# A macaron block on one core: scores of the first 64 queries made in the projection phase, table and gate loads placed behind the first reads, last result and next x moved in three pieces

## What was changed

The scores of the first unit become a tile `s` of the projection phase, after the third pair of key and value tiles, in one of the three PSUM slots; ScalarE copies them to a buffer of their own, and SyncE writes them to the scratch there and loads the second unit's queries in the same phase. In the attention phase SyncE begins with the reads of the first three groups; the loads of the gate, of `z_tab` and of `step_tab` come after them, and GpSimd waits for the tables only at the first step that uses them. In the last feed-forward each of the three batches of rows is stored when it is updated, and the same rows of the next x are loaded right after.

```diff
@@ -269,12 +269,14 @@
                     if fetch_next:
                         fetch_next(sp)
                     if final:
-                        sp.wait_ge(x_updated, len(HIDDEN))
-                        sp.dma_start(out[b].rearrange("(t p) d -> p t d", p=P), y[:, :, :]).then_inc(stored, 16)
-
-                        sp.dma_start(x_sb[:, :, :], x[1 - b].rearrange("(t p) d -> p t d", p=P)).then_inc(loaded, 16)
-                        sp.wait_ge(stored, 16)
-                        sp.wait_ge(loaded, 16)
+                        result, other = out[b].rearrange("(t p) d -> p t d", p=P), x[1 - b].rearrange("(t p) d -> p t d", p=P)
+                        for k, (t0, t1) in enumerate(HIDDEN):
+                            sp.wait_ge(x_updated, k + 1)
+                            sp.dma_start(result[:, t0:t1, :], y[:, t0:t1, :]).then_inc(stored, 16)
+
+                            sp.dma_start(x_sb[:, t0:t1, :], other[:, t0:t1, :]).then_inc(loaded, 16)
+                        sp.wait_ge(stored, 16 * len(HIDDEN))
+                        sp.wait_ge(loaded, 16 * len(HIDDEN))
 
                 @block.vector
                 def _(dve):
@@ -522,6 +524,7 @@
 
             with ExitStack() as f:
                 w, memk, bias, hscale, gate_weights_in, inputs_in = inputs
+                S0 = (MEM + 64) // 2
                 stats = sb(f, "p_stats", [P, NT, 6])
                 mv = sb(f, "p_mv", [P, NT, 2])
                 std = sb(f, "p_std", [P, NT])
@@ -555,7 +558,12 @@
                 turned_read = sem("p_turned_read")
                 q_stored = [sem(f"p_q_stored{k}") for k in range(2)]
                 first_queries_in = sem("p_first_queries_in")
+                first_written = sem("p_first_written")
                 mem_values_in = sem("p_mem_values_in")
+                first_scores = sb(f, "p_first_scores", [P, H, S0])
+                first_made = sem("p_first_made")
+                first_staged = sem("p_first_staged")
+                next_queries_in = sem("p_next_queries_in")
                 g_sig = sem("p_g_sig")
                 g_ready = sem("p_g_ready")
                 g_stored = sem("p_g_stored")
@@ -565,6 +573,8 @@
 
                 tiles = ([("g", c, P) for c in range(PAIRS)] + [("q", c, P) for c in range(NT)]
                          + [(kind, c, m) for c, (_, m) in enumerate(chunks(J)) for kind in "kv"])
+
+                tiles.insert(2 * NT + 6, ("s", 0, P))
                 tiles[-3], tiles[-2] = tiles[-2], tiles[-3]
                 normed = [n for n, (kind, _, _) in enumerate(tiles) if kind in "kq"]
                 order = {n: k for k, n in enumerate(normed)}
@@ -594,12 +604,19 @@
                         if c == 1:
                             sp.wait_ge(q_stored[0], 32)
                             sp.dma_start(qT[:, :, :], q_dram[0]).then_inc(first_queries_in, 16)
+                    sp.wait_ge(first_staged, 1)
+                    for c in range(2):
+                        rows = s_dram[0, :, :, 0:2 * S0].rearrange("q h (c n) -> c q h n", c=2)
+                        sp.dma_start(rows[c], first_scores[64 * c:64 * c + 64]).then_inc(first_written, 16)
+                    sp.wait_ge(q_stored[0], 32)
+                    sp.dma_start(qT[:, :, :], q_dram[1]).then_inc(next_queries_in, 16)
                     sp.wait_ge(proj_read, 1)
                     sp.dma_start(v_sb[0:MEM, 0, :], mem_v).then_inc(mem_values_in, 16)
                     sp.wait_ge(mem_values_in, 16)
                     sp.wait_ge(inputs_in, 16 * 5)
                     sp.wait_ge(g_stored, 16 * PAIRS)
-                    sp.wait_ge(first_queries_in, 16)
+                    sp.wait_ge(next_queries_in, 16)
+                    sp.wait_ge(first_written, 32)
                     for k in range(2):
                         sp.wait_ge(q_stored[k], 16 * NT)
 
@@ -673,6 +690,10 @@
                             a.activation(v_sb[0:m, c, :], proj[0:m, n % 3, :], ACT.Copy).then_inc(proj_read, 1)
                             if turned_after(n) >= 0:
                                 copy_turned(turned_after(n))
+                        elif kind == "s":
+                            a.activation(first_scores[:, :, :].rearrange("p (a k) n -> p k a n", k=2),
+                                         proj[:, n % 3, :].rearrange("p (k x) -> p k x", k=2)[:, :, 0:PAIRS * S0].rearrange(
+                                             "p k (a n) -> p k a n", n=S0), ACT.Copy).then_inc(first_staged, 1)
                         elif kind == "g":
                             act.wait_ge(gate_weights_in, 16 * 4)
                             a.activation(gates[:, c, :], proj[:, n % 3, :], ACT.Sigmoid,
@@ -707,6 +728,8 @@
                             pe.wait_ge(proj_read, c + 1)
                         elif kind == "g":
                             pe.wait_ge(g_sig, c + 1)
+                        elif kind == "s":
+                            pe.wait_ge(first_staged, 1)
                         else:
                             pe.wait_ge(rows_ready, order[n] + 1)
 
@@ -720,11 +743,26 @@
                                                ident[0:m, 0:m])
                         ins.then_inc(turned_ready, 1)
 
+                    def first_unit(o):
+                        pe.wait_ge(first_queries_in, 16)
+                        pe.wait_ge(turned_read, NT + 1)
+                        for p in range(PAIRS):
+                            for c in range(2):
+                                for k in range(2):
+                                    a0 = k * BANK + p * S0
+                                    ins = te.matmul(o[64 * c:64 * c + 64, a0:a0 + S0], qT[64 * k:64 * k + 64, p, :],
+                                                    kT[64 * k:64 * k + 64, p, S0 * c:S0 * (c + 1)],
+                                                    start=True, stop=True)
+                        ins.then_inc(proj_ready, 1)
+
                     for n, (kind, c, m) in enumerate(tiles):
                         if n >= 3:
                             slot_free(n - 3)
                         if n == PAIRS:
                             pe.wait_ge(inputs_in, 16 * 5)
+                        if kind == "s":
+                            first_unit(proj[:, n % 3, :])
+                            continue
                         for s in range(2):
                             o = proj[0:m, n % 3, s * BANK:(s + 1) * BANK]
                             if kind == "g":
@@ -771,9 +809,6 @@
                 keys = sb(f, "a_keys", [P, J])
                 unused = sb(f, "a_unused", [P, J], BF16)
                 attnT = sb(f, "a_attnT", [P, KC - 1, RING, P])
-
-                stage_first = attnT[:, KC - 2, :, :].rearrange("p r x -> p (r x)")[:, 0:H * (width_of(0) // 2)].rearrange(
-                    "p (h n) -> p h n", h=H)
                 attnT_last = sb(f, "a_attnT_last", [P, G, P])
                 top = sb(f, "a_top", [P, TOPK])
                 nearest = sb(f, "a_nearest", [P, WINDOW])
@@ -816,7 +851,6 @@
                 pool_step = sem("a_pool_step")
                 qk_ready = sem("a_qk_ready")
                 qk_staged = sem("a_qk_staged")
-                first_written = sem("a_first_written")
                 written = [sem(f"a_written{k}") for k in range(2)]
                 gathered = [sem(f"a_gathered{k}") for k in range(2 * SLOTS)]
                 mix_ready = sem("a_mix_ready")
@@ -891,7 +925,7 @@
 
                 def qk_count(u, p):
 
-                    return 1 if u == 0 else 1 + sum(rounds[1:u]) * PAIRS + rounds[u] * (p + 1)
+                    return sum(rounds[1:u]) * PAIRS + rounds[u] * (p + 1)
 
                 def mix_count(t):
 
@@ -979,9 +1013,7 @@
                     def read_group(t):
 
                         u, g = divmod(t, G)
-                        if t == 0:
-                            sp.wait_ge(first_written, 32)
-                        elif g == 0:
+                        if g == 0 and u >= 1:
                             for k in range(2):
                                 sp.wait_ge(written[k], 128 * (u + rounds[u] - 1))
                         if slot_user(t) >= 0:
@@ -997,17 +1029,11 @@
                         if p % 4 == 3 and u + 1 < UNITS:
                             load_queries(u + 1, p // 4)
 
-                    sp.wait_ge(qk_staged, qk_count(0, PAIRS - 1))
-                    for c in range(2):
-                        rows = s_dram[0, :, :, 0:width[0]].rearrange("q h (c n) -> c q h n", c=2)
-                        sp.dma_start(rows[c], stage_first[64 * c:64 * c + 64]).then_inc(first_written, 16)
-                    load_queries(1, 0)
-                    load_queries(1, 1)
+                    for t in range(SLOTS):
+                        read_group(t)
                     load_gates(0)
                     sp.dma_start(z_tab[:, :, :], z_table).then_inc(consts_in, 16)
                     sp.dma_start(step_tab[:, :, :], step_table).then_inc(consts_in, 16)
-                    for t in range(SLOTS):
```

(28 more changed lines are left out.)

## The program it belongs to

```python
def attention(x, Wq, Wk, Wv, W_pre_th, W_post_th, mem_k, mem_v, head_scale, Wg, bg, Wo):   # H = 16 heads of 64, 4 memory keys
    q, k, v = heads(x @ Wq), heads(x @ Wk), heads(x @ Wv)
    k, v = concat([mem_k, k]), concat([mem_v, v])               # 1028 keys
    q, k = l2norm(q), l2norm(k)
    dots = einsum('bhid,bhjd->bhij', q, k) * 10.0
    dots = einsum('hg,bgij->bhij', W_pre_th, dots)              # mix the heads
    dots = where(causal, mask_value, dots)
    vk = top_k(dots, 64)[0][..., -1:]
    attn = softmax(where(dots < vk, mask_value, dots))
    attn = einsum('hg,bgij->bhij', W_post_th, attn)
    out = einsum('bhij,bhjd->bhid', attn, v) * head_scale
    return (merge(out) * sigmoid(x @ Wg + bg)) @ Wo

def ffn(x, w_gate, w_up, w_down):                               # every operand FP4-quantised in blocks of 16
    return fp4_linear(silu(fp4_linear(x, w_gate)) * fp4_linear(x, w_up), w_down)

x = x + 0.5 * ffn(layernorm(x)); x = x + attention(layernorm(x)); x = x + 0.5 * ffn(layernorm(x))   # x: 2 x 1024 x 128, float32
```

## Where the time went without the edit

| | |
|---|---|
| time, median of 3 runs | 1761.42 us (1761.05 to 1763.28) |
| the profiled execution: its own time, its span | 1771.65 us, 1770.0 us |
| busy share: PE, PEld, DVE, ACT, POOL | 69%, 47%, 78%, 68%, 48% |
| TensorE's granted clock, mean over the span | 0.811 of full speed |
| loads of queries, 128 KB each, median from issue to landing | 2.7 us |
| stores of a pair's scores, 128.5 KB each, median from issue to landing | 2.6 us |

### Its profile

How to read it: one execution, slowest core, us unless ns; L and a number is a source line. 1 busy time by engine, 2 the same in 40 slices (tenths; PEclk the granted TensorE clock), 3 DMA queues, 4 the chain that set the end, 5 groups by cost and what they waited for, 6 DMA issues and landing times. The chain is left out here.

```text
span 1770.0 us, 59571 instructions
## 1 busy us (share of the span) xinstructions
PE 1219.5 (69%) x21809; PEld 835.2 (47%) x21809; DVE 1372.7 (78%) x4597; ACT 1198.1 (68%) x2753; POOL 855.9 (48%) x2255
## 2 busy tenths in 40 slices
PE   2589357777787778666636874677767777777565
PEld 1444246555555555446424432565545454445453
DVE  6756167889999999984856652678899999999846
ACT  1256257788899999874223552667889999998722
POOL 1000167777776766551100002777777777665510
PEclk9699555789889999877667995566898999998866
DMA  3041334466667676510030513345556677674100
GB/s 106 5 156 41 56 80 102 115 142 147 157 155 177 176 178 156 128 44 21 0 99 26 158 25 61 87 99 130 140 142 167 167 173 174 165 173 98 23 20 24
DMA packets 248552, 189.95 MB, mean 107 GB/s; under 512 B 119712, under 2 KB 244320, under 8 KB 248176
## 3 DMA queue, kind: packets, MB, share of 16 engines
q1 hardware_dynamic: 248176, 185.43, 42.9%
HBM read 95.14 MB, written 90.21 MB: 105 GB/s over the span
## 5 line engine op out<-in xcount | busy, mean ns | idle before, releaser
L1044 POOL TENSOR_SCALAR a_first<-a_z_tab,a_sigma,a_mv 128x2 f32<-128x2 f32 x240 | 221.1, 921 | 141.4 <-DVE a_sigma L1246 141.0
L1460 PE MATMUL a_at_ps<-a_post,a_probs 64*64 64x64 f32 x10176 | 254.8, 252 | 25.0 <-ACT a_attnT L1359 22.4
L1412 PE MATMUL a_qk_ps<-kT,qT 64*64 64x257 f32 (+14 forms) x2048 | 207.3, 482 | 53.0 <-ACT a_stage L1312 35.5
L1429 PE MATMUL a_mix_ps<-a_regrouped,mix_pre 64*64 64x4 f32 (+62 forms) x2064 | 197.7, 458 | 46.7 <-DMA a_regrouped<-score_scratch 30.0
L1460 PEld LDWEIGHTS a_at_ps<-a_post,a_probs 64*64 64x64 f32 x10176 | 212.8, 160 | 32.4 <-ACT a_attnT L1359 21.4
L1445 PE MATMUL a_o_ps<-a_ones,a_hit 128*1 128x1 f32 x480 | 45.2, 163 | 253.9 <-issue 168.5
L1312 ACT ACTIVATE a_stage<-a_qk_ps 128x514 f32<-128x514 f32 (+14 forms) x256 | 156.5, 612 | 91.5 <-DMA score_scratch<-a_stage 57.9
L1335 ACT ACTIVATE a_unused<-a_mixed,a_negt 128x76 bf16<-128x76 f32 (+29 forms) x240 | 180.5, 752 | 51.0 <-POOL a_negt L1055 47.3
L1124 DVE TENSOR_SCALAR_CACHE_REDUCE a_mixed<-a_mix_ps 128x20 f32<-128x20 f32 (+51 forms) x256 | 179.0, 699 | 35.8 <-PE a_mix_ps L1433 34.7
L1359 ACT ACTIVATE a_attnT<-a_at_ps 128x1024 f32<-128x1024 f32 (+7 forms) x256 | 174.6, 682 | 39.9 <-PE a_at_ps L1460 38.2
L1191 DVE SCALAR_TENSOR_TENSOR a_probs<-a_shifted,a_kth,a_probs 128x76 f32<-128x76 f32 (+29 forms) x240 | 188.4, 785 | 4.5 <-ACT a_hits L1348 4.1
(11 more groups left out here) (172 smaller groups left out, 2570.6 us busy)
## 6 DMA issues: line engine op xcount, KB each, us to landing
score_scratch<-a_stage SPq DMA_DIRECT2D x64, 128.5 KB, 2.6
gate_scratch<-p_gates SPq DMA_DIRECT2D x16, 512.0 KB, 2.6
q_scratch<-p_q_out SPq DMA_DIRECT2D x32, 256.0 KB, 3.5
a_gate_u<-gate_scratch SPq DMA_DIRECT2D x32, 256.0 KB, 3.8
score_scratch<-a_stage SPq DMA_DIRECT2D x32, 241.0 KB, 3.6
qT<-q_scratch SPq DMA_DIRECT2D x60, 128.0 KB, 2.7
score_scratch<-a_stage SPq DMA_DIRECT2D x32, 225.0 KB, 3.2
score_scratch<-a_stage SPq DMA_DIRECT2D x32, 209.0 KB, 3.3
```

The costliest lines, as they stand in the source:

```text
L1044: g.tensor_scalar(first[:, k, :], z_tab[:, t, :], cell(sigma, t), mv[:, k, 0:1], ALU.mult, ALU.subtract).then_inc(threshold[0], 1)
L1412: ins = te.matmul(qk_ps[64 * c:64 * c + 64, k, 0:n], qT[64 * k:64 * k + 64, p, :], kT[64 * k:64 * k + 64, p, a0:a0 + n], start=True, stop= ...
L1429: ins = te.matmul(mix_ps[64 * b:64 * b + 64, c, 0:n], mix_pre[half_rows, :], slot(t)[half_rows, b, n1 * r:n1 * r + n], start=True, stop=no ...
L1460: ins = te.matmul(at_ps[64 * k:64 * k + 64, b, 64 * j:64 * j + 64], probs[half_rows, t % PROBS, a0 + 64 * k:a0 + 64 * k + 64], post[half_r ...
```

## Timing with the edit

The edit saved 0.86% of the run time.

| | before | after |
|---|---|---|
| time, median of 4 runs each | 1762.35 us (1761.05 to 1776.83) | 1747.85 us (1740.65 to 1750.02) |
| ratio, 95% interval | 1 | 0.9914 [0.9887, 0.9942] |
| span of the profiled execution, mean granted clock of TensorE | 1770.0 us, 0.811 | 1744.2 us, 0.824 |

What follows compares the result with a forecast made beforehand. No engine's throughput was taken to bound the kernel where the change acts, but waits for the first scores' DRAM round trip and for x; 2 x (7.5 - 1.6 + 2) = 15.8 us gave 1746 us, 8 in 10 between 1738 and 1754.

Steps and rivals of the forecast that it cites:

- Everything at the start of the attention waits for the round trip of the first scores: Attention start: SyncE's six reads are issued only at 189.79, when the first scores have landed; TensorE begins at 179.96.
- The attention start moves up by 7.5 us in each half: Attention start: second unit's writes begin 8.2 us earlier, less 0.7 for the gate's transfer: 7.5 us per batch entry.
- The new tile costs the projections 1.6 us, once: Projections: the next key tile waits for the previous key tile's normalisation, one delay of about 1.6 us, hiding the tile.
- The opposing case: Projections and attention start: 1.6 us in each of six remaining key rounds, early reads win 4 us; about 1769 us; slower 0.02.
- The loop's end gains 2 us in each half: Loop end: SyncE's 4.6 us wait for x falls to about a 128 KB load's 2.7 us, 2 us saved.
- What follows shifts as a whole: After the second unit's writes: the steps are a chain of such transfers and should shift as a whole.
- The sum: Whole kernel: 2 x (7.5 - 1.6 + 2) = 15.8 us saved, so about 1746 us.
- The clock may be granted otherwise: TensorE's clock, 0.811 on the mean, may be granted otherwise once idle time is gone; leaves the range's lower side open.

## Looking back

### Why the prediction was right, and which terms were off

The main cause: at the start of each attention phase the kernel waited for the first unit's scores to go to DRAM and come back, and just as long for the second unit's queries; after the change that trip and that load lie beside the projections. The second unit's writes, on which the rest of the phase hangs, go out 6.7 and 5.7 us after the phase's start instead of 13.8 and 13.1 us. That is 14.5 us in the two halves, less 3.5 us that the new tile costs the projections. With this part of the change alone, the last result and the next x moved whole as before, the kernel took 0.9932 of the time before [0.9905, 0.9959], 12 us less; with everything 0.9914 [0.9887, 0.9942]. The forecast was 1746 us, and 1747.85 us was measured.

- *Everything at the start of the attention waits for the round trip of the first scores.* This names one of two waits. The second unit's queries were just as late in the kernel before: TensorE waited for them until 190.01, and the reads of the first scores were issued at 189.79. The change loads these queries early too, so both waits went; what the early scores would be worth without the early queries no run shows.
- *The attention start moves up by 7.5 us in each half.* 7.1 and 7.35 us by the traces, in part by luck, as two misses offset each other. SyncE's issues were to take 5.6 us and took 6.66 us in the first half, where the six reads needed 4.79 us instead of 3.9, and 5.74 us in the second. In exchange, the gate's transfer beside the writes was to cost 0.7 us and cost about 0.1: ScalarE's next stage follows the first write's issue after 2.78 us, 2.65 us before.
- *The new tile costs the projections 1.6 us, once.* 1.77 us in both halves, from the first key tile to the start of the attention (48.3 us before, 50.0 after), by the mechanism named: the key tile after it waits for the normalisation of the key tile before, which ends 0.06 us ahead of its start (151.19, 151.25). The opposing case, that each later key tile pays again and the early reads win only 4 us, did not come: the later tiles start 4.3 to 4.6 us apart, as before, and the writes behind the reads won 7 us.
- *The loop's end gains 2 us in each half.* Mis-sized: 2.9 and 3.0 us. The step that failed took the landing of a 128 KB load of queries (2.7 us) for the last quarter of x, and set that time, which counts from the issue, against a wait of 4.6 us, which counts from the issue's end. The quarter lands about 2.1 us after its issue (0.38 us of issue and 1.7 us of wait), where all of x took about 5.0 (0.41 and 4.6): 0.6 us lay in the size, 0.4 us in the two ways of counting. The Trainium skill, in "DMA: Bandwidth & Descriptors", section "Anatomy of one DMA — SWDGE (gpsimd) path", gives about 2.0 us of fixed cost and bytes over 436 GB/s for GpSimd's queue, an estimate of 2.3 us for 128 KB and 3.2 us for 512 KB; the quarter on SyncE's queue agrees, while the whole x took longer, and why no run here shows.
- *What follows shifts as a whole.* Borne out: with the reads of both phases held back so that the second unit's writes went out 32.4 us later in all, the time grew by 29 us, 6.4 us either way, and what follows those writes took no less time in that trace (682.3 and 680.7 us, beside 680.6 and 680.4).
- *The sum.* The trace's terms give 16.8 us where the forecast had 15.8, as its misses partly cancel; the times say 14.5 us by the medians, 15 us [10, 20] by the ratio, and 13 us [9, 18] in a second comparison of the same two kernels (0.9925). Both sums lie in both intervals; whether the missing 2 to 4 us of the trace's sum are scatter or are absorbed in the phases, these runs do not tell.
- *The clock may be granted otherwise.* It varies, but not by this change. The profiled spans differ by 25.8 us, 9.0 more than the edited places show, and most of that lies in stretches with the same instructions. The first attention phase's stretch took 685.5 us at a granted clock of 0.79 before and 680.6 us at 0.81 after. With the pieces of x alone, so with the first scores made late as before, it took 680.8 us; with the early scores alone 687.8 us at 0.80. Long and short stretches come with either program: over both halves of all traces they average 682.1 us without the early scores (four) and 681.2 us with them (twelve).

Two parts of the change gave less than they seem to. Fetching gate and tables behind the first reads brings the first mix (the matmul that mixes the heads) forward by some 2 us and the time by nothing that shows: with them put back ahead, 0.9927 [0.9904, 0.9951] of the kernel before, beside 0.9925 [0.9899, 0.9950] for the whole change on the same chip; by the traces the second unit's writes go out some 0.4 to 0.7 us earlier in most halves. And the three pieces of x, 5.9 us by the traces, show in the times only as 0.9989 [0.9967, 1.0011] when made alone. Their gain rests on the trace and on an estimate at equal granted clock (a straight line through the runs of both kernels), which gives 4.8 us, 2.6 to 7.0.

### What to carry to other kernels

Where a phase starts with a round trip through DRAM, make its first piece in the phase before, where the trip runs beside other work, and look for a second wait that ends at the same place (here the next queries), as it has to go too. The piece costs what it delays where it is put (here 1.8 us, by the slot it takes). The gain is read from when the *next* dependent transfer is issued (here the second unit's writes), not from when the first result arrives. One engine that issues all transfers is a list: reordering what stands in it helps only if the one that paces the rest moves up. And compare stretches of the same instructions before crediting a difference of two spans to an edit: here 9 of 26 us belonged to the execution.

### What the hardware showed

The executions of the one unchanged kernel spread from 1751 to 1779 us on one chip (35 runs), with mean granted clocks of TensorE between 0.800 and 0.832; a straight line through them falls by 7.7 us for each 0.01 of granted clock (correlation -0.75), and by 9.1 us on another chip (23 runs, -0.86). So an effect of 15 us lies within the spread of one program, though TensorE's matmuls are busy for only 69% of the span. The stages differ too: up to the projections of the first half all programs here are the same, and their first matmul there came 84.4 to 87.9 us after the start in eight traces (granted 0.88 up to there in the shortest, 0.84 in the longest). In the attention the fastest stretches seen, from the second unit's first write to the last feed-forward's first update with the gate loaded first, had 0.82 in both halves (view by windows):

```profile
186.24:862.61 676.37, 475.17 (x10370) 337.88 (x10368) 569.74 (x2091) 518.61 (x1254) 413.05 (x1096) 0.82 0.49 118
1045.61:1722.63 677.02, 476.42 (x10362) 339.04 (x10362) 569.39 (x2087) 519.18 (x1254) 413.45 (x1096) 0.82 0.49 118
```

VectorE's, ScalarE's and GpSimd's busy times are the same to within 3 us in all these stretches; only TensorE's moves, from 488 to 475 us, with the clock. The mean clock does not settle the length alone: with only the pieces of x changed, the second half's stretch had the same 0.82 and the same 475 us of TensorE, and took 679.9 us. Such means are mixtures: at the start of the attention phases, where TensorE mostly waits, the rows grant 0.50, the lower of its two levels (1.2 GHz), as in the first 25 us of that stretch in the kernel before (same view):

```profile
193.70:218.70 25.00, 9.66 (x168) 6.95 (x168) 4.32 (x39) 5.45 (x17) 2.09 (x8) 0.50 0.26 49
```

TensorE was busy for 10 of these 25 us. The Trainium skill, in "TensorE: Matmul & The Clock Gate", section "What's actually happening", describes just two levels, and that idling leads to the lower one; this row agrees. Why one execution gets 0.80 and the next 0.83 for the same program, no run here shows.
